# The selection of the top 16 keys as a product, and two attention items interwoven on DVE in the last stage

### What does this kernel compute?

```python
h = tok(x)                              # 4 sequences of 746 tokens, 128 channels
h = h + attn0(layernorm(h))             # 8 heads, masked softmax
h = h + ffn0(layernorm(h))              # product keys: 64 rows of a table gathered per token
h = h + attn1(layernorm(h))             # 8 heads, only the 16 largest scores of a row count
h = h + ffn1(layernorm(h))              # 8 experts, top 2
# attn1, per sequence and head:
logit = einsum('bmd,bld->bml', q * scale, k)
_, idx = top_k(logit, 16)
aw = softmax(einsum('bmd,bmkd->bmk', q * scale, k[idx]))
out = einsum('bmk,bmkd->bmd', aw, v[idx])
```

### Which lines change?

The select becomes one `tensor_tensor_reduce`. The replaced scores hold -2^126 instead of -1e30, and the product of replaced scores and exponentials times -2^-126 is the exponential itself where a score was taken. Where none was taken it is below 1e-35. The maximum that the instruction also gives is stored and not used.

In the last sequence's stage DVE runs the first half of item n+1 between the steps of item n. PE computes scores three items ahead instead of two. ACT does an item's steps in another order.

```diff
@@ DVE, top16 (the first 144 items)
-                dve.match_replace(w_n, top[:, 0:8], s_n, NEG).then_inc(top_self, 1)
+                dve.match_replace(w_n, top[:, 0:8], s_n, TAKEN).then_inc(top_self, 1)
...
-                dve.match_replace(w_n, top[:, 8:16], w_n, NEG).then_inc(top_self, 1)
+                dve.match_replace(w_n, top[:, 8:16], w_n, TAKEN).then_inc(top_self, 1)
...
-                dve.scalar_tensor_tensor(p_n, w_n, NEG, p_n, ALU.is_equal, ALU.mult).then_inc(p_ready, 1)
+                dve.tensor_tensor_reduce(p_n, w_n, p_n, 1.0 / TAKEN, 0.0, ALU.mult, ALU.max,
+                                         p_max[:, n % 2:n % 2 + 1]).then_inc(p_ready, 1)
@@ DVE, the last 48 items
-            def top16_alone(n):
-                s_n, w_n = s1[n % 2][:, 0:T_REAL], w_rest[n % 4]
-                top = m16[:, n % 2, :]
-                scores_read(n)
-                settle(dve.max(top[:, 0:8], s_n))
-                dve.tensor_scalar(negmax[:, n % 3:n % 3 + 1], top[:, 0:1], -SCALE1, None,
-                                  ALU.mult).then_inc(s_max, 1)
-                settle(dve.match_replace(w_n, top[:, 0:8], s_n, NEG))
-                settle(dve.max(top[:, 8:16], w_n))
-                dve.match_replace(w_n, top[:, 8:16], w_n, NEG).then_inc(s_rest, 1)
+            def first8(n):
+                scores_read(n)
+                dve.max(m16[:, n % 2, 0:8], s1[n % 2][:, 0:T_REAL]).then_inc(top_self, 1)
+
+            def first8_out(n):
+                top = m16[:, n % 2, :]
+                dve.wait_ge(top_self, 1)
+                dve.sem_inc(top_self, -1)
+                dve.tensor_scalar(negmax[:, n % 3:n % 3 + 1], top[:, 0:1], -SCALE1, None,
+                                  ALU.mult).then_inc(s_max, 1)
+                dve.match_replace(w_rest[n % 4], top[:, 0:8], s1[n % 2][:, 0:T_REAL], NEG).then_inc(first_out, 1)
+
+            def next8(n):
+                dve.wait_ge(first_out, 1)
+                dve.sem_inc(first_out, -1)
+                dve.max(m16[:, n % 2, 8:16], w_rest[n % 4]).then_inc(next_self, 1)
+
+            def next8_out(n):
+                w_n = w_rest[n % 4]
+                dve.wait_ge(next_self, 1)
+                dve.sem_inc(next_self, -1)
+                dve.match_replace(w_n, m16[:, n % 2, 8:16], w_n, NEG).then_inc(s_rest, 1)
...
             dve.sem_inc(s_free, 1)
+            first8(D_ITEMS)
+            first8_out(D_ITEMS)
             for n in range(D_ITEMS, ITEMS1):
-                top16_alone(n)
+                if n + 1 < ITEMS1:
+                    first8(n + 1)
+                next8(n)
+                if n + 1 < ITEMS1:
+                    first8_out(n + 1)
+                next8_out(n)
                 item_end(n, BANK_X)
@@ PE, tick1 (within `elif n == D_ITEMS:`, and after it)
                     scores(1, slot1(n + 1), n + 1)
-                if D_ITEMS <= n and n + 2 < ITEMS1:
                     scores(1, slot1(n + 2), n + 2)
+                elif n + 3 < ITEMS1:
+                    scores(1, slot1(n + 3), n + 3)
                 if 1 <= n <= ITEMS1:
                     transposes(1, n - 1, n == 1)
                 if 2 <= n <= ITEMS1 + 1:
                     values(1, slot1(n - 2), n - 2, n - 2 == ITEMS1 - 1)
+                if n == D_ITEMS:
+                    scores(1, slot1(n + 3), n + 3)
@@ ACT, the last 48 items
+            exp_all_alone(D_ITEMS)
+            copy_scores(D_ITEMS + 1)
             for n in range(D_ITEMS, ITEMS1 + 2):
                 if D_ITEMS < n <= ITEMS1:
                     exp_rest(n - 1)
+                move(1, n - 2)
+                if n + 1 < ITEMS1:
+                    exp_all_alone(n + 1)
+                if n + 2 < ITEMS1:
+                    copy_scores(n + 2)
                 if n < ITEMS1:
-                    exp_all_alone(n)
                     between_items(n, BANK_X, BANK_X)
                     for b, i, f in gating(n - 2):
                         gates(b, i, f, BANK_X)
-                move(1, n - 2)
-                if n + 1 < ITEMS1:
-                    copy_scores(n + 1)
```

More of the change, by code:

```diff
@@ L37 @@
 NEG = -1.0e30
+TAKEN = -(2.0 ** 126)
 SCALE0 = DH ** -0.5
@@ L99, in audio_tower @@
         negmax = sb("negmax", [ROWS, 3])
+        p_max = sb("p_max", [ROWS, 2])
         x2T = sb("x2T", [C, ROWS])
@@ L154, in audio_tower @@
         top_self = sem("top_self")
+        next_self = sem("next_self")
+        first_out = sem("first_out")
         pk_self = sem("pk_self")
```

### Where does the old version spend its time?

One profiled execution on the slowest core, in us unless ns is written; L12 is line 12 of the kernel. 1 busy time (PEld: TensorE's weight loads), 2 busy tenths in 40 slices (PEclk: granted clock), 3 DMA queues, 4 the chain that ended last, 5 costly groups with the idle time before them and its releaser, 6 DMA issues. The chain is left out here.

```text
span 3033.9 us, 45032 instructions
## 1 busy us (share of the span) xinstructions
PE 2343.1 (77%) x11680; PEld 1602.0 (53%) x11680; DVE 2103.2 (69%) x8078; ACT 1532.2 (51%) x3268; POOL 1860.9 (61%) x1780
## 2 busy tenths in 40 slices
PE   5677787787867677786777677877776688889999
PEld 3445555565645455564565455655555466644444
DVE  3444535444568877787888878788876678867776
ACT  2334535445545544554554544554444466666665
POOL 0253546456767777777777777777777023346776
PEclk7788988797977788778877888878878889999999
DMA  3122223223323333333333333333333010000000
GB/s 67 32 82 56 82 65 87 62 74 93 96 84 103 100 99 102 100 99 100 100 99 100 100 100 101 102 98 99 100 99 101 2 59 3 1 1 4 7 4 7
DMA packets 91891, 217.82 MB, mean 72 GB/s; under 512 B 37665, under 2 KB 40892, under 8 KB 91398
## 3 DMA queue, kind: packets, MB, share of 16 engines
q0 software_dynamic: 73728, 201.42, 23.2%
q1 hardware_dynamic: 17503, 13.49, 1.8%
q10 hardware_dynamic: 422, 0.16, 0.0%
HBM read 210.35 MB, written 1.53 MB: 70 GB/s over the span
## 5 line engine op out<-in xcount | busy, mean ns | idle before, releaser
L1642 POOL DMA_INDIRECT arena<-in_tables,idx x1536 | 1543.8, 1005 | 805.3 <-issue 452.3
L479 PE MATMUL psum<-att,v_b 125*17 125x125 f32 x3392 | 528.3, 311 | 50.6 <-PEq L475 50.6
L464 PE MATMUL psum<-ident,att 125*125 125x125 f32 x1696 | 325.1, 328 | 281.4 <-PEq L458 280.6
L464 PEld LDWEIGHTS psum<-ident,att 125*125 125x125 f32 x1696 | 280.7, 231 | 371.4 <-issue 359.0
L938 ACT ACTIVATE arena<-arena,vals 125x128 f32<-125x128 f32 x1536 | 465.7, 391 | 10.6 <-ACTq L934 6.5
L479 PEld LDWEIGHTS psum<-att,v_b 125*17 125x17 f32 x3392 | 343.7, 110 | 170.0 <-issue 78.1
L1364 DVE CUSTOM_DVE_ANT_0 arena<-arena,xn 125x128 f32<-125x128 f32 x1536 | 340.8, 286 | 84.4 <-DMA arena<-in_tables,idx 81.0
L596 PE MATMUL psum<-arena,ident 125*125 125x128 f32 (+1 forms) x2624 | 385.9, 307 | 4.3 <-PEq L593 4.2
L596 PEld LDWEIGHTS psum<-arena,ident 125*125 125x125 f32 x2624 | 348.9, 199 | 45.6 <-issue 28.2
L832 ACT ACTIVATE att<-att,negmax 125x746 f32<-125x746 f32 x144 | 131.8, 915 | 468.5 <-ACTq L831 465.0
L449 PE MATMUL psum<-QK,q_slot 128*125 128x512 f32 x384 | 250.5, 739 | 138.7 <-PEq L447 138.7
(11 more groups left out here) (170 smaller groups left out, 3270.1 us busy)
## 6 DMA issues: line engine op xcount, KB each, us to landing
arena<-in_tables,idx POOLq DMA_INDIRECT x1536
q_slot<-QK SPq DMA_DIRECT2D x384, 7.8 KB
arena<-in_W SPq DMA_DIRECT2D x2, 2048.0 KB, 10.2
arena<-in_x SPq DMA_DIRECT2D x5, 186.5 KB
stage<-in_mask SPq DMA_DIRECT2D x1, 793.5 KB
pkwq<-in_pkwq SPq DMA_DIRECT2D x1, 512.0 KB, 13.2
pkkeys<-in_pkkeys SPq DMA_DIRECT2D x1, 512.0 KB, 13.6
out<-h_tok SPq DMA_DIRECT2D x2, 250.0 KB
```

What stands on the lines that cost most here:

```text
L464: ins = pe.transpose(dst, pr[n % 3][:, ROWS * c:ROWS * (c + 1)], ident[0:ROWS, 0:ROWS])
L479: ins = pe.matmul(bank[BANK_O][row:row + VW, column:column + ROWS], v_b[:, par, h, c, :], pt[n % 2][:, ROWS * c:ROWS * (c + 1)], start=(c ...
L1642: pool.indirect_dma_start(out=G[:, c, r, :], out_offset=None, in_=t["tables"], in_offset=bass.IndirectOffsetOnAxis(ap=idx[p][:, k:k + 1], ...
```

### What were the times without the change?

| what | value |
|---|---|
| median of 3 runs | 3038.76 us |
| the profiled execution: time, span | 3035.7 us, 3033.9 us |
| busy over the span: PE, DVE, POOL, ACT | 77%, 69%, 61%, 51% |
| 600 to 1000 us: gathers (L1642) started, busy | 268, 261.96 us |
| 1000 to 1400 us | 300, 308.89 us |
| 1400 to 1800 us | 303, 306.90 us |
| 1800 to 2200 us | 299, 305.58 us |
| 1400 to 1600 us: DVE, PE busy | 166.78 us, 157.87 us |
| first and last of the 144 selects (L1175) start | 926.9 us, 2428.5 us |
| mean duration of a select (L1175), 125x746 | 0.936 us |
| last sequence's stage: first and last of the 48 subtractions on GpSimd (L1652) start | 2439.8 us, 2676.2 us |
| in it, 2500 to 2560 us: PE, DVE, ACT, POOL busy | 49.55, 50.30, 42.13, 19.64 us |
| granted TensorE clock there | 0.94 |

### Faster or slower?

New time over old: 1.0026, so close to no change.

The changed kernel takes 3044.16 us (median of 12 runs, 3040.05 to 3052.8); the kernel before, in the same comparison, 3038.41 us (12 runs). The ratio is 1.0026 with a 95% interval of 1.0017 to 1.0036: slower by 5 to 11 us. The forecast was 2978 us.

A forecast was written before the change was run, and what follows sets the result against it. GpSimd's gathers were taken to set the pace while rows are gathered, DVE's chain in the last sequence's stage. 3038.8 - 42 (gathers) - 19 (stage) = about 2978 us, range 2948 to 3006.

The forecast's parts named there:

- the stage, counted at 19 us gained: Last sequence's stage, where DVE is the chain: interweaving saves 0.4 us for each of 48 items, 19 us.
- The product and the gathers: Row gathers beside the select: reduce product avoids 0.4 us lengthening per item, about 134 items, 54 us, 42 after returned waits.
- The select's hold: GpSimd's gathers under the old select: lengthened 0.05 us each, 0.4 us per item's 8 gathers, 54 us over about 134 items.
- The plain item in the last sequence's stage: Last sequence's stage: 4.29 us per plain item before; new circle about 3.8 us, PE busy 4.1 us, gain taken 0.4 us.
- What lies between items stays: Last sequence's stage: work between items stays; a plain item takes 4.29 us, 5.03 us with what lies between.
- The rival named for a slower kernel: Product stalls gathers like old select; last stage's transposed copy comes 0.9 us late, plain item 4.7 us: 3060 us; slower 0.03.

### Why was the prediction wrong?

The measured rise comes from the last sequence's stage, where ACT's small copies were issued too late: with only that stage changed the kernel took 3048.34 us, 11 us more than before, and with the copies put ahead in the changed kernel it took 3004.1 us. The forecast missed by 66 us. About 38 us of that is the product, counted at 42 us and worth about 4, and about 30 us the stage, counted at 19 us gained.

**The product and the gathers: wrong, and the largest miss.** The prediction held that the old select lengthens gathers and that a reduce product does not, since a gather under one of the reduce products that DVE takes as dot products of gathered rows took 0.95 us. It counted 42 us for that. The select's hold was real and well sized: with no select in the first 144 items the kernel took 2980.45 us, 58 us less, and the gathers' busy time fell by 59.6 us (54 us had been estimated). But the product holds GpSimd about as long: a gather under it took 1.58 us, as under the old select, and with only the select exchanged for the product the time changed by a ratio of 0.9988 (0.9976 to 1.0001). The step that failed is the comparison. The dot products' instructions are 128 columns wide and last 0.28 us, the select is 746 wide and lasts 0.93 us; the prediction read a difference of width as a difference of kind. With the same product cut into six pieces of at most 125 columns the gathers' busy time fell by 47 us and the kernel took 3020.39 us. Width alone doesn't do it either: a gather under a MAX8 of 746 columns and 0.93 us, which reads one tensor, took 0.95 us. Both forms of the select read two inputs from SBUF. The Trainium skill, "SBUF — State Buffer", section "Who interferes with whom", says that a DVE instruction with two SBUF inputs contends with a GpSimd instruction that reads SBUF, and that the port pair the two share is an exclusive lock. If the gather counts as such a reader, the exchange of one two-input form for the other frees nothing by that rule; the 1.58 us under both forms agrees, and so do the 0.95 us under MAX8 and the gain from shorter instructions.

**The plain item in the last sequence's stage: right, and more than was counted.** DVE was to run the first half of the next item between the steps of an item. A plain item, one with no other work between it and the next, was then to be limited by the circle of two maxima, negated maximum, exponential and copy of the next scores. That was put at 3.8 us, and the item takes 3.77 us in place of 4.29. The prediction took 0.4 us a step of the 0.52. Over 47 steps the plain part gave 24.4 us. PE, which it named as the next limit with 4.1 us of busy time an item, did not stop it.

**What lies between items stays: wrong, and it turned a gain into a loss.** This is the main cause of the measured rise. The prediction left the work between items (output projections, transposed tiles, gates) at what it cost before and put nothing down for it. But the change also moved ACT's small copies (the attention output before its projection, the transposed tiles, the gates) behind the exponential of item n+1 and the copy of the scores of item n+2. PE stands still at the product that needs such a copy, with the next item's transposes behind it in its program; then ACT waits for these and DVE for its scores. One such item took 7.67 us in place of 4.3. What lies above the plain items grew from 34.9 to 62.7 us, so the 47 steps took 239.9 us in place of 236.5. With the small copies put ahead of that exponential, and nothing else changed, the steps took 212.4 us, 35.2 us of it above the plain items, that same item took 5.50 us, and the kernel 3004.1 us, ratio to before 0.9887. Of that fall, 27.5 us lies in these steps in the profiled runs. The same delay of the copies in the kernel before alone made it slower by a ratio of 1.0017, with items behind late copies at up to 7.32 us in place of 5.01 and others shorter. With the old select put back the changed kernel took 3048.34 us, so the rise is the stage's and not the product's. Another 4.4 us of the rise in the profiled runs is the end of the stage. The last item has none to be woven with, which costs DVE 1.2 us; the rest stays open.

**The rival named for a slower kernel** had the product stall gathers as the old select does, which happened, and the copy of the transposed weights delay each plain item to 4.7 us, which did not: plain items took 3.77 us. The delay was in the places between.

What the slower products after PE's waits add by themselves was not separated: in the place looked at the granted clock was 0.66 over five microseconds, and a pair of score products took 2.01 us in place of 1.12. Such drops are in the kernel with the copies ahead too (0.66 from 2499.9 to 2504.9 us), and in the kernel before (0.79 from 2513 to 2521 us).

### What carries over to other kernels?

When an engine's steps are put in another order to overlap two items, look up every small copy in its loop that another engine waits for with more work behind it, and place it ahead of the long operations: with a copy of 0.27 us issued late an item took 7.67 us, with it issued ahead 5.50 us, and such places together ate a gain of 24 us. When an instruction is replaced to free a neighbour, compare instructions of the same width and the same number of inputs. Long DVE instructions that read two SBUF tensors beside GpSimd's gathers are worth cutting up, as far as DVE has time for it: here six pieces took the kernel to a ratio of 0.9932.

### What did the runs show of the hardware?

- An indirect gather issued by GpSimd lasts 0.95 us undisturbed, 1.58 us when a DVE instruction of 0.93 us with two SBUF inputs has begun 0.17 us before, and 2.65 us when such instructions follow one another (the longest in both kernels). Under a MAX8 of 0.93 us, with one input, it lasts 0.95 us. Whether DVE compares and multiplies or multiplies and reduces makes little difference (1.35 and 1.39 us on average over the gathers that start under either).
- The same work in pieces of 125 columns, 0.28 us each, brought the gathers' mean from 1002 to 971 ns; with no select it is 966 ns. So almost the whole hold was avoidable without leaving out any of the computation, though longer waits for the buffer took back 33 of the 47 us.
- The score products ran at close to half speed after PE had stood still for about 2 us: in the changed kernel a pair took 2.01 us in place of 1.12, at a granted clock of 0.53, which is the lower level of 1.2 GHz; in the one with the copies ahead a pair took 1.73 us.
